# Attention scores from two fp32r parts instead of three bf16 parts, with pairs of heads in the two row halves of TensorE, and the work around them placed anew

**Profiler page.** One profiled execution on the slowest core, in us unless ns is written; L12 is line 12 of the kernel. 1 busy time (PEld: TensorE's weight loads), 2 busy tenths in 40 slices (PEclk: granted clock), 3 DMA queues, 4 the chain that ended last, 5 costly groups with the idle time before them and its releaser, 6 DMA issues.

```text
span 849.5 us, 11853 instructions
## 1 busy us (share of the span) xinstructions
PE 772.7 (91%) x4326; PEld 285.3 (34%) x4326; DVE 611.7 (72%) x1195; ACT 515.7 (61%) x1031; POOL 116.2 (14%) x123
## 2 busy tenths in 40 slices
PE   6888999999999999999999999999999999964960
PEld 4533223323233432232334323233343222453430
DVE  4379988888885688888856888888667877347330
ACT  3466577777775577777754777767557779340210
POOL 0245600000001020000000200001020000431561
PEclk9989899999999999999999999999999999996995
DMA  5998301011010020010100110101020340490235
GB/s 146 245 271 159 95 1 27 1 26 27 2 52 1 4 73 10 19 27 1 53 1 29 48 29 1 27 2 52 1 51 27 101 147 12 147 353 22 56 32 105
DMA packets 48373, 52.72 MB, mean 62 GB/s; under 512 B 7854, under 2 KB 44831, under 8 KB 47632
## 3 DMA queue, kind: packets, MB, share of 16 engines
q1 hardware_dynamic: 44652, 45.86, 20.2%
q0 software_dynamic: 2576, 5.25, 3.3%
q10 hardware_dynamic: 1088, 0.85, 0.4%
HBM read 35.25 MB, written 16.34 MB: 61 GB/s over the span
## 4 chain that ended last, share of the span: by engine, by line
PE 77%; DVE 8%; ACT 5%; DMA 4%; issue 2%; POOL 1%; SPq 1%; POOLq 0%; ACTq 0%
PE ps_v L1313 23%; PE ps_s L1336 20%; PE ps_a L1253 17%; DVE cmax L979 4%; PE ps_m L1291 3%; PE ps_m L1285 3%; PE ps_s L1432 3%; ACT region L877 3%; PE ps_s L1214 2%; PE ps_a L1257 1%; DMA ctx_sb<-in_ctx_t 1%; PE ps_a L1414 1%; DVE finalists L1119 1%; DVE top_pos L1117 1%; DMA k_scr<-split_own 1%
## 5 line engine op out<-in xcount | busy, mean ns | idle before, releaser
L979 DVE TENSOR_REDUCE cmax<-ps_a 128x1 f32<-128x512 f32 x768 | 484.0, 682 | 110.9 <-PE ps_a L1253 110.7
L877 ACT ACTIVATE region<-ps_s 128x512 f32<-128x512 f32 (+1 forms) x807 | 420.9, 609 | 147.1 <-PE ps_s L1336 142.6
L1336 PE MATMUL ps_s<-region 99*128 99x512 bf16 (+1 forms) x807 | 305.6, 384 | 4.7 <-ACT region L877 3.7
L1253 PE MATMUL ps_a<-region 96*128 96x512 bf16 x768 | 292.4, 385 | 10.2 <-DVE cmax L979 6.5
L1313 PE MATMUL ps_v<-region 128*17 128x512 f32 (+1 forms) x1664 | 218.9, 598 | 0.7 <-ACT region L877 0.6
L1336 PEld LDWEIGHTS ps_s<-region 99*128 99x128 bf16 (+1 forms) x807 | 79.5, 99 | 227.3 <-ACT region L877 164.9
L1253 PEld LDWEIGHTS ps_a<-region 96*128 96x128 bf16 x768 | 75.9, 99 | 98.8 <-DVE cmax L979 44.6
L673 POOL TENSOR_TENSOR xn_t<-split_own,att_raw 128x512 f32<-128x512 f32 x6 | 7.5, 1270 | 388.2 <-DMA split_own<-inv_scr 388.2
L1313 PEld LDWEIGHTS ps_v<-region 128*17 128x17 f32 (+1 forms) x1664 | 27.6, 95 | 72.9 <-ACT region L877 68.7
L1202 PE MATMUL ps_s<-zeros 128*128 128x256 f32 x92 | 26.3, 449 | 15.3 <-DVE finalists L1119 14.1
L836 ACT ACTIVATE xn_t<-ps_m,b_sb 128x512 f32<-128x512 f32 x13 | 8.9, 687 | 36.8 <-PE ps_m L1285 36.8
(11 more groups left out here) (165 smaller groups left out, 467.4 us busy)
## 6 DMA issues: line engine op xcount, KB each, us to landing
region<-in_ew SPq DMA_DIRECT2D x10, 1024.0 KB, 12.0
region<-q_scr SPq DMA_DIRECT2D x16, 192.0 KB, 3.2
region<-q_scr SPq DMA_DIRECT2D x16, 128.0 KB, 3.0
odd_sum<-zeros SPq DMA_DIRECT2D x1, 2048.0 KB, 10.5
att_raw<-pv_raw SPq DMA_DIRECT2D x64, 32.0 KB, 2.0
out<-x SPq DMA_DIRECT2D x4, 512.0 KB, 3.7
out<-odd_sum POOLq DMA_DIRECT2D x1, 2048.0 KB, 12.7
region<-k_scr SPq DMA_DIRECT2D x3, 600.4 KB, 8.4
```

Source lines behind the costliest of these rows:

```text
L877: act.activation(probs[0:keys, (s.g * KT + kt) % 2, h, :], score_bank(s, j)[0:keys, :], ACT.Exp, scale=SCALE).then_inc(exp_done, 1)
L979: dve.reduce_max(into[:, h, t, c:c + 1], bank, AX.X).then_inc(a_free, 1)
L1253: last = pe.matmul(bank, q_rows[s.g][0:PARTS, h, cols], k_rows[s.g][0:PARTS, h, c * 512:(c + 1) * 512], start=True, stop=True)
L1336: pe.matmul(score_bank(s, j)[0:keys, :], k_rows[s.g][0:PARTS + 3, h, kt * 128:kt * 128 + keys], q_rows[s.g][0:PARTS + 3, h, :], start=True ...
```

**Timings so far.**

| what | value |
|---|---|
| median of 3 runs | 850.2 us |
| the profiled execution: time, span | 851.38 us, 849.5 us |
| TensorE matmul busy | 772.7 us (91%) |
| VectorE busy | 611.7 us (72%) |
| ScalarE busy | 515.7 us (61%) |
| chain that ended last: TensorE, VectorE, ScalarE, DMA | 77%, 8%, 5%, 4% |
| stretch 220 to 320 us: TensorE, VectorE, ScalarE busy | 98.99, 75.37, 65.02 us of 100 |
| stretch 320 to 420 us: the same | 98.71, 85.99, 74.55 us of 100 |
| 120 to 700 us: busy in the two MLP matmul lines (L1285, L1291) | 23.8 and 22.3 us |
| first score tile, last value matmul's end | 89.97 us, 728.39 us |

**Computes.**

```python
q = (x @ Wq + bq).reshape(B, N, NUM_HEADS, HEAD_DIM)     # of layernorm(x)
k = (y @ Wk + bk).reshape(B, M, NUM_HEADS, HEAD_DIM)
v = (y @ Wv + bv).reshape(B, M, NUM_HEADS, HEAD_DIM)
scores = jnp.einsum('bnhd,bmhd->bhnm', q, k) * scale
attn = jax.nn.softmax(scores, axis=-1)
out = jnp.einsum('bhnm,bmhd->bnhd', attn, v).reshape(B, N, IMAGE_DIM)
h = jax.nn.relu(out @ W1 + b1)
return h @ W2 + b2
...
x = x + jnp.tanh(g_xattn[0]) * _L0_xattn_ref(_layernorm(x, axis=-1), ctx_768, ...)
x = x + jnp.tanh(g_ffn[0]) * _L0_ffn_ref(_layernorm(x, axis=-1), ...)   # 16 experts, each on its top 64 tokens
```

**Modification.**

- q and k are kept in two fp32r parts (a high part rounded on writing, and the rest) instead of three bf16 parts. A head takes 48 rows (high by high, and both cross products), and 50 with the two rows of the maximum, instead of 96 and 99. The even head of a pair lies in rows 0 to 49, the odd one in rows 64 to 113. The score matmuls and those for the maxima take fp32r operands.
- The split takes one subtraction instead of three further operations. The parts go to DRAM as 4-byte numbers and come back by 4 DMAs for each group of heads.
- The pieces of 512 keys come alternately from the even and the odd head. The last 66 keys (one is repeated) go for two heads and two query tiles at a time. The maxima are taken 16 pieces further ahead.
- `ps_m` joins the three banks of the maxima as a ring of four. A unit (a small MLP piece, a transpose) takes the next bank of the ring.
- The MLP of a block, cut into 8 pieces of 256 columns (W1) and 8 of 128 (W2), goes one piece at a time over the next block's steps; in the last block it runs in the first two steps.
- The probabilities have three slots instead of two.
- In the last block, 12 of the 16 heads are scaled during the last step; the other four are turned, scaled and turned back on TensorE. Before, all went through DRAM.
- The prologue gets 14 small fp32 matmuls (`stay_awake`) ahead of the first maximum.

```diff
-K_WORDS, Q_WORDS, V_WORDS = HG * S // 2, HG * QB // 2, KT * HG * (DH + 1)
+K_WORDS, Q_WORDS, V_WORDS = PG * SP, PG * QB, KT * HG * (DH + 1)
+HALF = 64
+PARTS = 3 * DH
+HEAD_CHUNKS = [(2 * p + side, c) for p in range(PG) for c in range(WIDE) for side in range(2)]
+STEP_CHUNKS = [(t, h, c) for t in range(QT) for h, c in HEAD_CHUNKS + [(HG, 0), (HG + 1, 0)][:t % 2 * 2]]
+AHEAD = ACH + 16
...
+def rows_of(h, count):
+    return slice(h % 2 * HALF, h % 2 * HALF + count)
...
+        def scores_of(x):
+            return x.bitcast(F32R)
...
             def row_max(i):
...
+                bank_turn(i)
+                bank = ps_a[:, A_BANK[i], :]
+                rows = rows_of(h, PARTS)
                 if h < HG:
-                    last = pe.matmul(bank, q_rows[s.g][0:PARTS, h, cols],
-                                     k_rows[s.g][0:PARTS, h, c * 512:(c + 1) * 512], start=True, stop=True)
+                    last = pe.matmul(bank, scores_of(q_rows[s.g][rows, h // 2, t * 128:(t + 1) * 128]),
+                                     scores_of(k_rows[s.g][rows, h // 2, c * 512:(c + 1) * 512]),
+                                     start=True, stop=True)
                 else:
-                    for each in range(HG):
-                        last = pe.matmul(bank[:, each * REST:(each + 1) * REST], q_rows[s.g][0:PARTS, each, cols],
-                                         k_rows[s.g][0:PARTS, each, WIDE * 512:S], start=True, stop=True)
+                    for at, (tile, a) in enumerate((tile, a) for tile in (t - 1, t) for a in range(PG)):
+                        last = pe.matmul(bank[:, at * REST:(at + 1) * REST],
+                                         scores_of(q_rows[s.g][rows, a, tile * 128:(tile + 1) * 128]),
+                                         scores_of(k_rows[s.g][rows, a, WIDE * 512:SP]), start=True, stop=True)
...
+            def score(s, kt, h):
...
+                rows = rows_of(h, PARTS + 2)
+                pe.matmul(score_bank(s, j)[0:keys, :], scores_of(k_rows[s.g][rows, h // 2, kt * 128:kt * 128 + keys]),
+                          scores_of(q_rows[s.g][rows, h // 2, :]), start=True, stop=True).then_inc(scores_ready, 1)
...
                 for kt in range(KT):
-                    for h in range(HG):
...
-                        pe.matmul(score_bank(s, j)[0:keys, :], k_rows[s.g][0:PARTS + 3, h, kt * 128:kt * 128 + keys],
-                                  q_rows[s.g][0:PARTS + 3, h, :], start=True, stop=True).then_inc(scores_ready, 1)
-                        next_chunks(1)
-                    if kt:
-                        times_v(s, kt - 1)
-                    elif s.n0:
-                        times_v(s.after(-1), KT - 1)
-                    for at, name in plan(s.n0):
-                        if at == kt:
-                            unit(s, name)
-                    next_chunks(TILE_CHUNKS[kt] - HG)
+                    names = [name for at, name in plan(s.n0) if at == kt]
+                    score(s, kt, 0)
+                    score(s, kt, 1)
+                    next_chunks(1)
+                    if names and names != ["neg"]:
+                        for name in names:
+                            unit(s, name)
+                        next_chunks(1)
+                        score(s, kt, 2)
+                        score(s, kt, 3)
+                        next_chunks(1)
+                        values_before(kt)
+                        next_chunks(1)
+                    elif kt % 2 == 0:
+                        next_chunks(1)
+                        score(s, kt, 2)
+                        values_before(kt)
+                        if names:
+                            transpose_neg(s.after(1))
+                        score(s, kt, 3)
+                        next_chunks(2)
+                    else:
+                        next_chunks(1)
+                        score(s, kt, 2)
+                        score(s, kt, 3)
+                        next_chunks(1)
+                        values_before(kt)
+                        next_chunks(1)
...
-            stay_awake(4)
+            last_w1(0, 0)
+            turn_heads()
+            last_w1(1, 0)
+            turn_heads_back()
+            last_w1(2, 0)
+            last_w1(3, 0)
             pe.wait_ge(place_ready, 1)
-            to_slots(place, 0)
-            stay_awake(8)
-            for _, name in BC_UNITS + MLP_UNITS:
-                unit(past, name)
+            to_slots(place, early_slots)
+            pe.wait_ge(heads_in, 1)
+            for m in range(4):
+                last_w1(m, 1)
+            for name in BC_UNITS + MLP_UNITS:
+                if name.startswith("w2_"):
+                    unit(past, name)
```

More of the change, by code:

```diff
@@ L110, in plan @@
     units = []
-    if n >= NG:
-        units += MLP_UNITS if n % NG == 0 else LN_UNITS if n % NG == 1 else []
+    if NG <= n < STEPS:
+        table = EARLY_UNITS if n // NG == NB - 1 else SPREAD_UNITS
+        units += [(kt, name) for (g, kt), name in table if g == n % NG]
     if n < STEPS - 1:
@@ L122, in spare_bank_order, with row_max_ring, take @@
         order += [("neg", n + 1) if u == "neg" else (u, n // NG - 1) for _, u in plan(n)]
-    order += [(u, NB - 1) for _, u in BC_UNITS + MLP_UNITS + LN_UNITS]
+    order += [(u, NB - 1) for u in BC_UNITS + MLP_UNITS + LN_UNITS]
     return {key: k for k, key in enumerate(order)}
 ORDER = spare_bank_order()
+ARING, AFTER_UNIT = 4, 3
+def row_max_ring():
+    ahead = AHEAD
+    bank, before, last = {}, {}, {}
+    for c in range(ahead):
+        bank[c], before[c] = c % (ARING - 1), last.get(c % (ARING - 1))
+        last[bank[c]] = c
+    turn, back = [ARING - 1] + [(ahead + i) % (ARING - 1) for i in range(ARING - 1)], []
+    last[ARING - 1] = ("neg", 0)
+    bank[("neg", 0)] = ARING - 1
+    def take(user):
+        turn.extend(b for b, left in back if left == 0)
+        back[:] = [(b, left - 1) for b, left in back if left]
+        b = turn.pop(0)
+        bank[user], before[user], last[b] = b, last[b], user
+        if isinstance(user, int):
+            turn.append(b)
+        else:
+            back.append((b, AFTER_UNIT))
+    for n in range(STEPS):
+        for kt in range(KT):
+            for i in range(TILE_CHUNKS):
+                for at, name in plan(n):
+                    if at == kt and i == (2 if name == "neg" else 1):
+                        take((name, n + 1 if name == "neg" else n // NG - 1))
+                if ahead < STEPS * ACH:
+                    take(ahead)
+                    ahead += 1
+    return bank, before
+A_BANK, A_BEFORE = row_max_ring()
 def expert_dmas(layer):
@@ L189, in run_steps @@
         step(Step(n))
+def rows_of(h, count):
+    return slice(h % 2 * HALF, h % 2 * HALF + count)
 def row_max_chunks(n0):
[L194 to L199, removed]
+    first = AHEAD + n0 * ACH
+    return range(first, min(first + ACH, STEPS * ACH))
 def flamingo(nc, const, x, ctx_t, wq, b_qk, wk, wv, bv, w1, b1, w2, b2, wg, bg, gates, ew, eb, out):
@@ L433, in load_ones @@
             def load_ones():
+                sp.wait_ge(ones_ready, 1)
                 for g in range(NG):
-                    sp.dma_start(k_rows[g][PARTS:PARTS + 3, :, :].rearrange("p h s -> p (h s)"), const["ones"]
-                                 ).then_inc(ones_in, 16)
+                    for side in range(2):
+                        row = side * HALF + PARTS
+                        sp.dma_start(k_rows[g][row:row + 2, :, :].rearrange("p a s -> p (a s)"),
+                                     ones_sb[:, :]).then_inc(ones_in, 16)
             def load_mlp():
@@ new lines, in store, with relay_keys @@
+                sp.wait_ge(part1_ready, FILL_OF[c] + 1)
+                for j in range(2):
+                    if j and c in ON_VECTOR:
+                        sp.wait_ge(split_v, ON_VECTOR.index(c) + 1)
+                    elif j:
+                        sp.wait_ge(split_g, ON_GPSIMD.index(c) + 1)
+                    sp.dma_start(scr[:, j, :, c0:c0 + n], part(c, j, n)).then_inc(stored[c], 16)
+            def relay_keys(g, c0, n):
+                m, p0 = g // 2, g % 2 * PG
+                for side in range(2):
+                    src = k_scr[m][side * PM + p0:side * PM + p0 + PG, :, :, c0:c0 + n]
+                    row = side * HALF
+                    sp.dma_start(k_rows[g][row:row + DH, :, c0:c0 + n],
+                                 src[:, 0, :, :].rearrange("a d n -> d a n")).then_inc(k_relaid[g], 16)
+                    sp.dma_start(k_rows[g][row + DH:row + 3 * DH, :, c0:c0 + n],
+                                 src.rearrange("a j d n -> (j d) a n")).then_inc(k_relaid[g], 16)
@@ L487, in put_neg @@
-            def put_neg(s):
[L489 to L492, removed]
+                    if PROJ[c][:2] == ("k", g // 2):
+                        sp.wait_ge(stored[c], 32)
+                relay_keys(g, 0, SP)
+            def relay_first_keys(c):
+                sp.wait_ge(stored[c], 32)
```

(125 more changed lines are left out.)

361 lines of the change are left out of this document (185 added, 176 removed).

**Predicted.** The prediction took TensorE to bound the attention steps before the change, with VectorE next, though strict order would keep steps at 36.5 us. It summed 850 - 55 - 1 - 7 = 787 us, range 755 to 837 us.

**After the run.** The kernel now needs 1.7% less time.

The changed kernel takes 836.3 us (835.39 to 840.13, 4 runs); the kernel before, in the same rounds, takes 850.6 us (849.58 to 852.8, 4 runs). The ratio is 0.9832, with a 95% interval of 0.9807 to 0.9858: faster by 1.7%, or 14 us. The profiled executions have spans of 849.5 us before and 833.6 us after.

A forecast was written before the change was run, and what follows sets the result against it.

The forecast's parts named there:

- first 15 steps: Attention loop: 15 steps at 36.5 us instead of 39.9 us were to save about 15 x 3.7 = 55 us.
- last step: Last attention step: without maxima and near ScalarE's 13 x 2.06 = 27 us, it was to save 1 us.
- tail: After the loop: no round trip of the inverses and half of W1 moved ahead were to save 7 us.
- The pairs: Attention tiles: fp32r streams once and both row halves run together, so a tile costs TensorE 2.2 us instead of 2.84.
- VectorE would then be the bound: Attention steps: once TensorE is faster, VectorE is the next bound, with 33.6 us of work a step.
- The loads of weights: Attention tiles: fp32 loads of 190 ns, one after another, could make a tile 2.6 us and the kernel about 815 us.
- 36.5 us a step, with the MLP pieces hidden in TensorE's slack: Attention loop: engines in strict order miss VectorE's 33.6 us and take 36.5 us a step; spread-out MLP pieces cost nothing.
- the added matmuls in the prologue cost up to 4 us, the shorter split gives about as much back: Prologue: added matmuls cost up to 4 us and the shorter split returns about as much.
- The slower rival: Attention tiles: fp32r takes four passes, a tile 4.7 us, the kernel about 1200 us; chance of slower by over 0.5%: 0.05.

**Why the prediction was right in direction and wrong in size.**

The forecast was 787 us, 63 us less than before; the kernel took 836.3 us, 14 us less. Both the sign and the mechanism named first, pairs of matmuls in the two row halves, were right. What failed was what stood around it.

**Main cause.** Pairing and the new order shortened the attention loop by 32.6 us, and the prologue, which the forecast had put at no change, gave 22.0 us of that back: the first exponential came at 112.7 instead of 90.7 us. The loop itself gave less than forecast, because TensorE waited, and ran at half clock, around the MLP pieces. Part by part, from the traces (spans 849.5 and 833.6 us):

| part | forecast | measured |
|---|---|---|
| start to the first exponential | 0 | +22.0 us |
| first 15 steps | -55 us | -35.7 us |
| last step | -1 us | +3.1 us |
| tail | -7 us | -5.3 us |
| sum | -63 us | -15.9 us |

- **The pairs.** The forecast had fp32r streaming once and two matmuls at a time. Both are shown: two take 0.23 us in the chain of waits, where one took 0.22 us. With all of them in one row half, so that none ran in pairs, a step without MLP took 74.02 us at half clock, an estimated 37.0 us at full clock, against 33.87 us in pairs and 37.15 us before. The forecast said that VectorE would then be the bound, with 33.6 us of work a step. It is busy 31.75 of 33.87 us in a step without MLP and 33.1 us in one with it, and does twelve maxima in 7.50 us without a pause.
- **The loads of weights**, which the forecast named as a danger (190 ns against 98 ns, and then 2.6 us a tile), did take 189 ns. A tile of a step without MLP took 33.87 / 13 = 2.6 us too, but not for that reason: pairs follow each other at 0.23 us, with two loads of 189 ns in each, and in three such steps the weight loads stood 30.0 us waiting for ScalarE and 18.3 us for VectorE to free a bank.
- **The step "36.5 us a step, with the MLP pieces hidden in TensorE's slack" failed.** From copy to copy of the value bank, the 14 steps between the first and the last took 38.6 us each; before, 40.9 us. (The saving of 3.7 us a step was not worked out either: the forecast's own 39.9 and 36.5 us differ by 3.4, and its 39.9 us was a mean with the short last step in it.) Steps without MLP took 33.9 us, those of the two middle blocks 39.2 and 39.9 us on average, and the first two of the last block, which hold all 16 pieces, 43.5 and 43.8 us. In the middle blocks the work was not the main trouble, but its place in the order. TensorE takes instructions in order, and it stood 2.4 to 3.3 us before each block's first W1 piece, waiting for GpSimd's scaled attention, and some 1.4 us wherever a piece or the router matmul came right behind the transposed maxima, waiting for VectorE to empty that bank. After seven such waits the granted clock went to 0.50 for 3.4 to 6.8 us. With those pieces moved and the work unchanged, the two blocks fell from 156.7 and 159.6 to 147.7 and 147.6 us at clock 1.00, which is 36.9 us a step, and the kernel took 817.8 us. With six small matmuls added in the prologue and the loop left alone, the same blocks had 3.4 us of low clock each instead of 10.2 and 17.1 us and took 153.4 and 153.7 us. From that, as an estimate, some 4 us in each block were the waits themselves, and 5 and 8 us the half clock. A block of four steps without MLP would be 135.5 us, so even with the pieces moved 12 us of the MLP show. Before the change TensorE never waited for GpSimd there: GpSimd was done at 257.8 us, and the first W1 piece, one tile earlier in its step but in longer tiles, began at 259.0 us. The last block's crowded steps were not tested.
- **The step "the added matmuls in the prologue cost up to 4 us, the shorter split gives about as much back" failed**, and this is the largest single miss: the prologue grew by 22 us. The forecast had costed its arithmetic and not its DMA. q and k are now stored as two 4-byte parts instead of three 2-byte parts, 8 bytes for 6, with two stores for each projection instead of one, and their rows loaded by four transfers instead of three; the rows of ones take eight transfers (5.27 us of issuing) instead of four (1.32 us). By the time that SyncE issued the 2 MB of zeros it was 8 us late, and the next k rows were loaded 14 us late. At the end ScalarE must not write the third probability slot before the last q part has been stored, and that took 10.32 us from its issue at 102.11 us. Besides, TensorE ran at half clock from 50.6 to 74.5 us (for 6.8 us before). Removing one of these hardly helps. With the low clock gone, the first exponential came at 113.7 us; with the slot's wait taken off, at 109.3 us; with the 2 MB of zeros taken out of the queue, at 109.4 us. With all three it came at 100.9 us, still 10 us later than before the change, and both ScalarE and TensorE still waited for DMA. That run took 818.6 us, but 7.0 us of its gain lie in the loop. How much of the 22 us is bytes, how much the number of transfers, and how much the order of issue on SyncE, is open.
- **The last step and the tail.** Forecast 1 and 7 us saved. The tail gave 5.3 us. The last step saved nothing: from copy to copy it took 28.12 us instead of 25.01 us, at full clock in both. It now holds the scaling of 12 heads as well; that this is the reason is not shown.
- **The slower rival** (fp32r in four passes, about 1200 us) is ruled out by the 0.23 us.

**What to carry to other kernels.**

When the bound engine is made faster, look at what it used to arrive late for: each wait in its program order that was free because the engine was slow (a scaled input, a bank to be emptied) now stands open. Here moving the waiting work a few tiles later took 18.5 us off 836.3, more than the 14 us that the whole change had given. Cost the prologue by its transfers and by what each reused buffer must wait for, not by its arithmetic. Where limits stand behind one another, taking one away shows little (here 3.4 and 3.3 us earlier, and 1.1 us later, against 11.8 us together); take them away together before calling one harmless. And read from the trace where the time went: one edit of the prologue gained its 9 us in the loop, where nothing had been changed.

**What the runs showed of the hardware that was not expected.**

- TensorE, busy 798.64 of 800 us with fp32r matmuls of 48 and 50 rows in one row half (beside the fp32 value groups), was granted 0.50 of its clock, 1.2 GHz, from 43.9 to 1398.9 us. The same matmuls in both halves ran at 1.00 over whole steps (149.7 to 251.3 us). The kernel before, with bf16 matmuls of 96 and 99 rows, ran at 1.00 too (130.9 to 242.4 us). So a busy TensorE is not sure of its full clock. It is a single run, and no other run varied the rows, so the cause is not shown.
- The clock also fell after short idle moments: 2.39 us idle, then 6.6 us at 0.50. Not after each: after a wait of 1.42 us until 362.7 us it stayed at 1.00. In the same loop code, the run with six matmuls added in the prologue had four low stretches (17.1 us) where the changed kernel had seven (30.7 us).
- A pair of fp32r matmuls of 512 columns in two row halves takes 0.23 us, though each of their weight loads takes 189 ns, nearly twice the 98 ns of bf16.
- The low clock near the start of the maxima differed between kernels whose TensorE has the same instructions in the same order there: 23.9 us in the changed kernel, 10.2 us with the MLP pieces moved, 27.3 us with the third slot used later. Both kernels with six fp32 matmuls of 256 columns before the idle moment had none.
